# Cross-attention scores as one fp32 product instead of three products of split parts

## The edit

One fp32 copy of the scaled queries and one of the keys take the place of the high and low parts. Each score is one fp32 matmul of a head. ScalarE alone empties the projections from PSUM, and the two signals between ScalarE and VectorE go. The mask matmuls stay as they are.

```diff
-        k_hl, = phase(("k_hl", [P, 2, 2, N], F32R))
+        k_f, = phase(("k_f", [P, 2, N], F32))
-        q_hl = sb("q_hl", [P, 2, 2, N], F32R)
+        q_f = sb("q_f", [P, 2, N])
@@ VectorE
-                def low_q(oc):
-                    label = ("q", oc)
-                    dve.wait_ge(S["q_high"], oc + 1)
-                    free(dve.scalar_tensor_tensor(out=q_hl[:, oc % 2, 1, :], in0=where(label)[:, 0, :],
-                                                  scalar=SCALE, in1=q_hl[:, oc % 2, 0, :].bitcast(F32),
-                                                  op0=ALU.mult, op1=ALU.subtract), label)
-
-                def low_k(oc):
-                    label = ("k", oc)
-                    dve.wait_ge(S["k_high"], oc + 1)
-                    free(dve.tensor_tensor(k_hl[:, oc % 2, 1, :], where(label)[:, 0, :],
-                                           k_hl[:, oc % 2, 0, :].bitcast(F32), ALU.subtract), label)
...
-                        if qt == 1 and more:
-                            low_k(oc + 1)
-                        if qt == 2 and more:
-                            low_q(oc + 1)
@@ ScalarE
-                    act.mul(q_hl[:, oc % 2, 0, :], where(("q", oc))[:, 0, :], SCALE).then_inc(S["q_high"], 1)
+                    free(act.mul(q_f[:, oc % 2, :], where(label)[:, 0, :], SCALE), label)
...
-                    act.copy(k_hl[:, oc % 2, 0, :], where(("k", oc))[:, 0, :]).then_inc(S["k_high"], 1)
+                    free(act.copy(k_f[:, oc % 2, :], where(label)[:, 0, :]), label)
@@ TensorE
-                    for n, (i, k) in enumerate(((0, 0), (0, 1), (1, 0))):
-                        for j in range(2):
-                            rows = slice((2 * pr + j) * HD, (2 * pr + j + 1) * HD)
-                            pe.matmul(where(label)[:, j, 0:m], q_hl[rows, oc % 2, i, qt * P:(qt + 1) * P],
-                                      k_hl[rows, oc % 2, k, 0:m], start=(n == 0), stop=False)
+                    for j in range(2):
+                        rows = slice((2 * pr + j) * HD, (2 * pr + j + 1) * HD)
+                        pe.matmul(where(label)[:, j, 0:m], q_f[rows, oc % 2, qt * P:(qt + 1) * P],
+                                  k_f[rows, oc % 2, 0:m], start=True, stop=False)
```

More of the change, by code:

```diff
@@ L237, in decoder_layer @@
             "xt2_high",
-            "q_high", "k_high",
             "nmx_ready", "p2_ready", "values_done", "rx_ready",
@@ L871, in head @@
                         low_xt2(b * T + 2)
-                        low_k(b * OC)
                     if i == 19:
                         low_xt2(b * T + 3)
-                        low_q(b * OC)
                 for i in range(P1_STEPS):
@@ L943, in high_xt2, with take_q, take_k @@
                              where(label)[:, 0, :].rearrange("p (c k) -> p c k", c=C)).then_inc(S["xt2_high"], 1)
-                def high_q(oc):
-                    until_filled(act, ("q", oc))
+                def take_q(oc):
+                    label = ("q", oc)
+                    until_filled(act, label)
                     if oc >= 2:
                         until_filled(act, ("scores2", oc - 2, T - 1, 1))
-                    act.mul(q_hl[:, oc % 2, 0, :], where(("q", oc))[:, 0, :], SCALE).then_inc(S["q_high"], 1)
-                def high_k(oc):
+                    free(act.mul(q_f[:, oc % 2, :], where(label)[:, 0, :], SCALE), label)
+                def take_k(oc):
+                    label = ("k", oc)
                     if oc >= 2:
                         until_filled(act, ("scores2", oc - 2, T - 1, 1))
-                    until_filled(act, ("k", oc))
-                    act.copy(k_hl[:, oc % 2, 0, :], where(("k", oc))[:, 0, :]).then_inc(S["k_high"], 1)
+                    until_filled(act, label)
+                    free(act.copy(k_f[:, oc % 2, :], where(label)[:, 0, :]), label)
                 def exps(u, pr):
@@ L1021, in head @@
                     if i == 17:
-                        high_k(b * OC)
+                        take_k(b * OC)
                     if i == 19:
-                        high_q(b * OC)
+                        take_q(b * OC)
                 for i in range(P1_STEPS):
@@ L1041, in _ @@
                         if qt == 1 and more:
-                            high_k(oc + 1)
+                            take_k(oc + 1)
                         if qt == 2 and more:
-                            high_q(oc + 1)
+                            take_q(oc + 1)
                         take_probs(u, 0)
```

## The program it belongs to

```python
x = x + attn(layernorm(x))
# cross-attention, q = layernorm(x), latent_kv = ctx[:, :512]
qp = q @ Wq.T
k, v = split(latent_kv @ Wkv_expand.T, 2)
scores = einsum('bhqd,bhkd->bhqk', qh, kh) / sqrt(32)
scores = where(causal, scores, finfo.min)
out = einsum('bhqk,bhkd->bhqd', softmax(scores), vh)
x = x + out @ Wout.T
x = x + ffn(layernorm(x))
```

## Baseline

| | |
|---|---|
| measured, median of 3 | 1795.61 us |
| the profiled execution's own time | 1798.01 us |
| its span | 1796.2 us, 31869 instructions |
| PE (TensorE) busy | 1435.2 us, 80%, 11616 matmuls |
| PEld (weight loads) busy | 874.5 us, 49% |
| DVE (VectorE) busy | 1178.7 us, 66% |
| ACT (ScalarE) busy | 861.2 us, 48% |
| POOL (GpSimd) busy | 547.4 us, 30% |
| chain that ended last | PE 43%, DVE 29%, ACT 9%, issue 9% |
| mean granted TensorE clock | 0.908 of full speed |

### One profiled run, no edit

The page is one execution under the profiler, slowest core; times in us unless marked ns, Lnnn a source line. Parts: engine busy times, 40 slices in busy tenths (PEclk is TensorE's granted clock), DMA queues, the critical chain, the costliest instruction groups (busy, mean ns, idle before and its releaser), DMA issues.

```text
span 1796.2 us, 31869 instructions
## 1 busy us (share of the span) xinstructions
PE 1435.2 (80%) x11616; PEld 874.5 (49%) x11616; DVE 1178.7 (66%) x2539; ACT 861.2 (48%) x2098; POOL 547.4 (30%) x494
## 2 busy tenths in 40 slices
PE   1224899789988899889988899879988899789987
PEld 0113565446634565446644565446644565446633
DVE  8993455865578555865577556865578555865576
ACT  2442454455635554455635554455635554455522
POOL 5871000640046101640046101640046100640045
PEclk9999899998999899898998799897999899998998
DMA  5311000010000001010000000010000000000001
GB/s 181 112 46 36 1 1 25 7 25 1 2 24 13 18 1 24 7 24 1 2 24 13 18 2 24 7 24 1 2 24 13 18 1 25 7 19 1 2 1 24
DMA packets 25287, 36.10 MB, mean 20 GB/s; under 512 B 2480, under 2 KB 10672, under 8 KB 25136
## 3 DMA queue, kind: packets, MB, share of 16 engines
q1 hardware_dynamic: 25136, 34.09, 7.1%
HBM read 25.69 MB, written 8.39 MB: 19 GB/s over the span
## 4 chain that ended last, share of the span: by engine, by line
PE 43%; DVE 29%; ACT 9%; issue 9%; POOL 2%; DMA 0%; SPq 0%; ACTq 0%; DVEq 0%; POOLq 0%
PE psum L526 9%; PE psum L1110 7%; PE psum L1127 7%; PE psum L1148 5%; DVE top L820 5%; PE psum L1164 4%; DVE inter L846 3%; DVE nmx L770 3%; PE psum L1187 3%; PE psum L1209 2%; PE psum L1113 2%; DVE q L816 2%; ACT silu L1007 2%; DVE pt L783 2%; PE psum L1136 2%
## 5 line engine op out<-in xcount | busy, mean ns | idle before, releaser
L503 POOL TENSOR_TENSOR rstd<-var_eps,minus_half 128x1 f32<-128x1 f32 x96 | 59.8, 623 | 894.9 <-DVE var_eps L497 894.9
L969 ACT ACTIVATE p<-psum,nmx 128x384 f32<-128x384 f32 (+3 forms) x512 | 265.8, 526 | 68.4 <-DVE nmx L770 64.0
L770 DVE TENSOR_REDUCE nmx<-psum 128x2 f32<-128x256 f32 (+3 forms) x256 | 210.7, 823 | 114.6 <-PE psum L1113 114.6
L783 DVE COPY pt<-psum 128x128 f32<-128x128 f32 (+3 forms) x256 | 124.6, 487 | 193.9 <-PE psum L1127 193.5
L1127 PE MATMUL psum<-ident,p 128*128 128x128 f32 x1280 | 206.4, 289 | 21.1 <-ACT pt L993 18.1
L1110 PE MATMUL psum<-k_hl,q_hl 32*128 32x128 f32 (+3 forms) x1536 | 204.3, 373 | 16.4 <-DVE q_hl L757 11.7
L691 POOL TENSOR_TENSOR inter<-inter,rscale 128x512 f32<-128x512 f32 x128 | 141.3, 1104 | 209.8 <-DVE rscale L854 209.2
L1209 PE MATMUL psum<-wd_sb,iq_t 128*128 128x512 bf16 x512 | 147.6, 415 | 37.8 <-DVE x_res L863 28.1
L993 ACT COPY pt<-psum 128x128 f32<-128x128 f32 (+3 forms) x256 | 109.3, 427 | 141.6 <-PE psum L1127 140.2
L1127 PEld LDWEIGHTS psum<-ident,p 128*128 128x128 f32 x1280 | 143.8, 146 | 56.0 <-ACT pt L993 26.6
L1187 PE MATMUL psum<-wg_sb,xq_t 128*128 128x512 bf16 x512 | 148.9, 418 | 26.2 <-ACT xq_t L1000 21.7
(11 more groups left out here) (104 smaller groups left out, 2397.5 us busy)
## 6 DMA issues: line engine op xcount, KB each, us to landing
x_in<-in_x_dram SPq DMA_DIRECT2D x32, 256.0 KB, 4.1
out_dram<-x_res SPq DMA_DIRECT2D x64, 128.0 KB, 2.4
w_raw<-in_w_gate_dram SPq DMA_DIRECT2D x16, 256.0 KB, 2.8
w_raw<-in_w_up_dram SPq DMA_DIRECT2D x16, 256.0 KB, 3.2
w_raw<-in_w_down_dram SPq DMA_DIRECT2D x16, 256.0 KB, 3.8
ctx_in<-in_ctx_t_dram SPq DMA_DIRECT2D x8, 256.0 KB, 2.9
wq_raw<-in_wq_t_dram SPq DMA_DIRECT2D x1, 1024.0 KB, 8.0
wo_sb<-in_wo_t_dram SPq DMA_DIRECT2D x1, 1024.0 KB, 10.2
```

The source lines that it names most:

```text
L770: dve.tensor_reduce(nmx2[:, u % UNITS, 2 * pr:2 * pr + 2], where(("scores2", oc, qt, pr))[:, :, 0:(qt + 1) * P], AX_X, ALU.max, negate=Tru ...
L783: free(dve.tensor_copy(pt2[:, hh, 0:m], where(label)[:, 0, 0:m]), label)
L969: ins = act.activation(p2[:, (4 * u + hh) % P2_RING, 0:m], where(label)[:, hh % 2, 0:m], ACT.Exp, bias=nmx2[:, u % UNITS, hh:hh + 1], accu ...
```

## On the chip

Change in run time: -1.2%.

The changed kernel takes 1773.36 us, the median of 4 runs (1770.30 to 1777.41), against 1794.53 us of the kernel before in the same comparison. The ratio is 0.9882, with a 95% interval of 0.9858 to 0.9906: faster by 1.2%. The profiled execution took 1770.3 us, its span is 1767.3 us, and its mean granted clock is 0.926 of full speed (0.908 before).

A forecast was written before the change was run, and what follows sets the result against it. The prediction took TensorE to set the pace in the attention stage: 1796 + 42 (fp32 products) + 20 (stagger) - 20 (VectorE relief), about 1838 us, range 1795 to 1925, with chance 0.82 of slower.

The forecast's parts named there:

- the price of VectorE's side: Attention stage: 64 residual passes no longer formed by VectorE, mostly hidden behind TensorE, together estimated at -20 us.
- the price of the fp32 products: Score matmuls: two full fp32 products replacing six split ones cost about +42 us by columns and +20 us of stagger.
- the slope of a 512-wide full fp32 matmul: Read from the output product, 1.84 ns a column; a score block gains 0.51 ns a column, about +42 us.
- a stagger of the two heads: Score blocks: one head's instructions both precede the other's, estimated at 0.08 us on each of 256 blocks, +20 us.
- The serial case: Score matmuls: if the two heads do not overlap in fp32, 190 us extra at worst, setting the upper side.
- The wait for the queries at the start of the stages: Eight attention-stage waits for the query residual, 11.7 us in total, have about 0.7 us each on the path.
- The case for a gain that the prediction named: Score blocks: four weight loads save 24 us, products cost 32, no stagger, VectorE relief 20; about 1784 us; faster 0.12.

## Afterwards

### Why the prediction was wrong

The forecast was slower, 1838 us with a range of 1795 to 1925; the kernel became faster, 1773 us.

**The main cause of the gain.** In each batch VectorE formed the residual of the next chunk's keys (the low part, 0.68 us) ahead of the reciprocals of the running unit, and TensorE's next transpose waits for those. At two places of an attention stage TensorE stood still for 0.53 us because of it, two microseconds after a wait of 0.84 us for a copy. Behind that the trace shows the clock at 1.2 instead of 2.4 GHz for 3.4 us, mostly over the query projection, which took 4.08 us instead of 3.02. From one 512-wide score block to the next it took 7.66 us before and 5.57 after: 2.1 us, twice in each of eight batches, 33 us. Three runs show that it is this pass and its place. The kernel before with only this pass moved behind the reciprocals, all work kept, took 1766.9 us against 1795.8. With the pass left out and three products kept it took 1761.3. The changed kernel with this one pass put back took 1795.1 instead of 1773.4.

**The step that failed: both prices in the sum.** The forecast is 65 us too high. Of these, 24 lie in the price of VectorE's side, and 41 in the price of the fp32 products. Either error alone would have hidden the gain: with the products right and VectorE's side at its guess the sum is 1797 us, with VectorE's side right and the products at their price 1814.

**VectorE's side was worth more.** The prediction put the 64 residual passes at -20 us, as a guess at relief beside TensorE, since "most are hidden behind TensorE". With both residuals gone and the three products kept the kernel took 1752.4 us against 1796.1: -43.7 us, twice the guess. The profile before had the signs. TensorE waited 39.4 us in 64 waits for the reciprocals, the most frequent of its waits, and the order of VectorE's instructions has the residual in front of some of them. Only 16 of the 64 were the key residual's, 0.53 us each: with the pass moved, 31.0 us remain. The mean clock of 0.908 said that time was spent at half clock; what it fell on was not asked, and the sum had no term for it.

**The price of the products was too high.** The prediction took +42 us from the slope of a 512-wide full fp32 matmul and +20 us for a stagger of the two heads. The score matmuls were busy 22.4 us longer in all, and the time they cost, against a kernel without residuals and with three products, is 21.0 us. Two terms were mis-sized. The slope of the old block was read between 256 and 512 columns (0.34 us) and used from zero, while from 128 to 256 it grew only 0.07 us, and the new block grows by 0.64 us from 128 to 512 columns, 1.67 ns a column instead of the 1.84 taken; so at 128 columns the new block is shorter, 0.49 against 0.55 us. By the blocks' own times the term is 64 x 0.31 = 20 us. And there is no stagger: the first matmuls of the two heads start 6 ns apart, and the new block of 512 columns takes 1.13 us.

**What held.** The two heads do overlap in fp32. Four fp32 instructions of 512 columns, one behind the other, took 1.88 us in the output product, and the four of a score block take 1.13. The serial case that set the upper side, up to 190 us, does not occur. The Trainium skill's page "TensorE: Matmul & The Clock Gate", section "Part 3: Packing small matmuls — row/col tiling", states that matmuls in different row groups run at the same time; for fp32 the trace agrees, 1.13 against 1.88 us. The wait for the queries at the start of the stages went from 11.7 to 5.9 us, as the prediction had it (0.7 us at each of eight).

**The case for a gain that the prediction named came near the time for another reason.** It gave 1784 us by 24 us for four weight loads instead of six in each block, and the same 20 us of relief. A block got shorter at 128 columns only, by 0.06 us, and longer at the three other widths.

**The products' price was not the same in both settings.** With the residuals kept, fp32 products cost nothing (1795.6 against 1796.1 us); without them they cost 21.0. In the first case the longer blocks also came with less half clock in the attention stages, 140 against 191 us in all. How these stretches fall is part of the price of any change here, and single prices do not add up.

**On the clock.** That the pass in its old place costs the time is shown by runs; that the fall of the clock comes from the waits is read from traces, and they show that waits are not enough. In the kernel before the fall to 1.2 GHz follows waits of 0.84 and 0.53 us at all 16 places. With the pass put back into the changed kernel it follows waits of 0.72 and 0.37 us at 15 of 16. With fp32 products in the kernel before, the same waits of 0.72 and 0.37 us stand at the same places, and the clock stays at 2.4 GHz at 15 of 16: there a place costs 6.14 - 5.57 = 0.6 us instead of 2.1. That kernel was no faster all the same. Its attention stages are 18.3 us longer than those of the changed kernel, of which about 10 are these places, and it has 17.1 us of half clock at the start of a stage where the changed kernel mostly has 13.7. The same page of the Trainium skill states in "What's actually happening" that the slow state is the default and that activity releases the throttle. By that rule, the trace of the kernel before agrees on the direction: behind waits it has the low clock, and behind full work the high one again.

**What stays open.** What decides whether two such waits are followed by the half clock is not shown. A third half-clock stretch, at 96 us of six of the eight attention stages of the kernel before, over the output products, costs about 1.5 us each time (a stage with it against a like one without: 1.5 and 1.7 us), some 9 us in all. It is in no other kernel that was run: it is gone with the pass only moved, with it left out, with fp32 products alone, and also in the changed kernel with the pass put back. No run isolates it. The account of the eight attention stages (each from its first score matmul to the end of its last output product), 26.5 us shorter in the two profiled executions, is then 33 us for the two places (their own longer blocks are in it) and 9 us for this stretch, less 17 us for the other longer blocks: 25 us. The rest of the span is 2.5 us shorter. The waits for the queries at the start of the stages, 5.8 us less, lie there; so some 3 us were lost elsewhere in the rest, where half clock grew from 138 to 149 us.

### What to carry to other kernels

When an engine off the busiest path does a small pass, ask what stands behind it in that engine's order: 0.68 us ahead of a result that TensorE needs cost 29 us in the kernel before and 22 us in the changed one, as much as all the extra matmul work of the fp32 products. Moving the pass behind the result gave those 29 us without any change of the computation. And when TensorE's mean granted clock is under 1, look at which waits come before each half-clock stretch and which matmuls lie under it, before pricing a change by matmul columns.

### What the runs showed of the hardware

- The mean clock is a poor guide to time. The kernel with the key residual moved has 0.902 in its profile and takes 1766.9 us; the changed kernel with the residual back has 0.929 and takes 1795.1. Half clock over the projection and the matmuls beside it costs 7.66 - 0.53 - 5.40 = 1.7 us for 3.4 (5.40 us is the way between the same two score blocks with the residual moved). In the parts between two attention stages it costs less. In the kernel before such a part takes 92.9 us with 13.7 as with 17.1 us at half clock, and 95.0 us with 23.9; with the key residual moved 94.8 us with 27.3.
- Two full fp32 score products of 32 rows and 512 columns take 1.13 us side by side; six fp32r matmuls, three for each head, take 0.96 to 0.97. So full fp32 is only 0.17 us dearer than the three split products, and at 128 columns it is 0.06 us cheaper.
- A wait of 0.53 us came with a loss of about 2.1 us where the clock fell behind it, four times its own length. Where the clock did not fall behind a wait of 0.37 us, 0.6 us were lost.
